# Two weight matrices dequantised in small tiles inside an earlier stage

### What does this kernel compute?

```python
def dequant(q, scales, g):                     # fc1_q (1024, 4096), fc2_q (4096, 1024), int32
    K, N = q.shape
    w = (q.astype(float32) - 128.0).reshape(K // g, g, N) * scales[:, None, :]
    return w.reshape(K, N)

# layer 0, x is (16, 2048, 1024)
x = x + 0.5 * ternary_ffn(layernorm(x))        # stage 1
x = x + linear_attn_block(layernorm(x))        # stage 2: linear attention + an inner FFN (w1, gelu, w2)
x = x + 0.5 * ternary_ffn(layernorm(x))        # stage 3
# layer 1
x = x + 0.5 * quant_ffn(x)                     # stage 4: silu(ln(x) @ dequant(fc1) + b) @ dequant(fc2) ...
x = x + softmax_attn(layernorm(x))             # stage 5
x = x + 0.5 * quant_ffn(x)                     # stage 6
```

### Which lines change?

The two dequantisations leave the preparation. `_deq` becomes a generator that yields after each tile, in a small buffer at the tail of the arena and in tiles of 256 columns (before: 512 for `fc1`, 1024 for `fc2`). In stage 2 some tiles are emitted at chosen points: three ahead of each of the 8 token tiles of the layernorm pass, four ahead of each of the 16 token tiles of the key/value part, and four ahead of each of the 16 tiles of the inner feed-forward block. What is left is emitted at the end of stage 2, followed by a fence. The body of `_deq` is otherwise unchanged.

```diff
+    def pump_side(self, n):
+        while n > 0 and self.side_work:
+            try:
+                next(self.side_work[0])
+                n -= 1
+            except StopIteration:
+                self.side_work.pop(0)
+
+    def drain_side(self):
+        while self.side_work:
+            try:
+                next(self.side_work[0])
+            except StopIteration:
+                self.side_work.pop(0)
+        if self.side_res:
+            self.arena.release_tail(self.side_res)
+            self.side_res = None
...
     def emit_prep(self):
...
-        if 4 in stages or 6 in stages:
-            self._deq(("fc1_p", "fc1s_p", "s_fc1", FC, D, 512))
-            p.fence()
-            self._deq(("fc2_p", "fc2s_p", "s_fc2", DC, FF, 1024))
-            p.fence()
+        self.side_work = []
+        self.side_res = None
         p.fence()
...
-    def _deq(self, which):
+    def _deq(self, which, ar):
         qsrc, ssrc, dst, OC, IC, HIC = which
...
             otoks.append(self.dqs.dma(lambda e, oc=oc, hf=hf, buf=buf: e.dma_start(
                 out=ap[dst][oc, :, hf * HIC:(hf + 1) * HIC],
                 in_=qo[:, buf * HIC:(buf + 1) * HIC])))
+            yield
...
     def emit_ffn(self, cfg):
...
         for t in range(NT):
             col0 = t * TT
             half = t % 2
+            if cfg.get("pump_side"):
+                self.pump_side(4)
...
     def emit_alpha(self, kind, gam=None, bet=None, want_s=False):
...
         for t in range(T // 512):
+            self.pump_side(3)
             qd.append((t, make_gen(t)))
...
     def emit_l0attn(self):
...
+        if 4 in self.stages or 6 in self.stages:
+            HICQ = 256
+            dq_ar = self.arena.reserve_tail([
+                ("qi", [128, 3 * HICQ], I32),
+                ("qf", [128, 2 * HICQ], F32),
+                ("qs", [128, 2 * HICQ], F32),
+                ("qo", [128, 3 * HICQ], BF16),
+            ])
+            self.side_res = dq_ar["_need"]
+            self.side_work.append(self._deq(("fc1_p", "fc1s_p", "s_fc1", FC, D, HICQ), dq_ar))
+            self.side_work.append(self._deq(("fc2_p", "fc2s_p", "s_fc2", DC, FF, HICQ), dq_ar))
         a_toks = self.emit_alpha("l0attn", self.V_G1, self.V_BE1, want_s=True)
...
                 for tt in range(4):
                     col0 = soff + tt * 512
+                    self.pump_side(4)
                     p.wait("sync", p.mm)
...
     def emit_l0attn_inner(self):
...
             "act": ACTF.Gelu, "up_bias": self.V_B1, "h_rms": False,
+            "pump_side": True,
...
+        self.drain_side()
+        self.p.fence()
```

More of the change, by code:

```diff
@@ L140, in __init__, with reserve_tail, release_tail @@
         self.count = 0
+    def reserve_tail(self, specs):
+        self.count += 1
+        need = 0
+        for name, shape, dtype in specs:
+            need = ((need + 63) & ~63) + shape[1] * mybir.dt.size(dtype)
+        need = (need + 63) & ~63
+        self.size -= need
+        out = {}
+        off = self.size
+        for name, shape, dtype in specs:
+            off = (off + 63) & ~63
+            out[name] = self.nc.alloc_sbuf_tensor_at(
+                f"ar{self.count}_{name}", shape, dtype, offset=self.base + off)
+            off += shape[1] * mybir.dt.size(dtype)
+        out["_need"] = need
+        return out
+    def release_tail(self, need):
+        self.size += need
     def layout(self, specs):
@@ L385, in _deq @@
         NB = 3
[L386 to L391, removed]
         qi, qf, qs, qo = ar["qi"], ar["qf"], ar["qs"], ar["qo"]
```

### What did one profiled run look like?

One profiled execution on the slowest core, in us unless ns is written; L12 is line 12 of the kernel. 1 busy time (PEld: TensorE's weight loads), 2 busy tenths in 40 slices (PEclk: granted clock), 3 DMA queues, 4 the chain that ended last, 5 costly groups with the idle time before them and its releaser, 6 DMA issues.

```text
span 15419.8 us, 132255 instructions; the slowest of 8 cores (15296.3 to 15419.8 us)
## 1 busy us (share of the span) xinstructions
PE 9307.7 (60%) x37544; PEld 3990.0 (26%) x37544; DVE 3798.0 (25%) x7519; ACT 3499.8 (23%) x6196; POOL 4.9 (0%) x13
## 2 busy tenths in 40 slices
PE   0000388834443455556788778847767777777887
PEld 0000133321111144444333333321111111113443
DVE  0111112262333321111121232232212122222231
ACT  0321233220000021111333222222413233132221
POOL 0000000000000000000000000000000000000000
PEclk9999999956665588888899899965566555657788
DMA  9424333311111144444333333310010000102334
GB/s 148 136 88 130 112 106 101 97 50 57 40 39 47 40 138 142 143 148 144 101 108 104 92 99 106 109 49 29 17 38 25 29 26 21 34 17 63 101 95 140
DMA packets 692027, 1275.68 MB, mean 83 GB/s; under 512 B 52993, under 2 KB 200833, under 8 KB 688258
## 3 DMA queue, kind: packets, MB, share of 16 engines
q1 hardware_dynamic: 690162, 1233.66, 25.9%
q0 software_dynamic: 1168, 33.56, 1.8%
HBM read 1199.89 MB, written 134.22 MB: 87 GB/s over the span
## 4 chain that ended last, share of the span: by engine, by line
PE 43%; DVE 19%; DMA 18%; ACT 8%; issue 7%; another core or an unknown queue 2%; DVEq 1%; SPq 1%; ACTq 0%
PE pb L751 13%; PE pb L824 7%; PE pb L1396 3%; DMA ar_urng<-s_w 3%; PE pb L1359 3%; DVE ar_zbs L1408 3%; DMA ar_x2t<-s_x 3%; DMA ar_drng<-s_w 2%; PE pb L1427 2%; DMA ar_urng<-s_fc 2%; PE pb L1332 2%; DMA ar_drng<-s_wdn 1%; PE pb L1256 1%; DVE ar_zq L1146 1%
## 5 line engine op out<-in xcount | busy, mean ns | idle before, releaser
L751 PE MATMUL pb<-ar_x2t,ar_urng 128*128 128x512 bf16 (+1 forms) x12288 | 2507.0, 359 | 577.8 <-DMA ar_urng<-s_w 399.7
L824 PE MATMUL pb<-ar_ht,ar_drng 128*128 128x512 bf16 (+1 forms) x12288 | 2514.3, 362 | 402.5 <-DMA ar_drng<-s_w 247.2
L824 PEld LDWEIGHTS pb<-ar_ht,ar_drng 128*128 128x128 bf16 x12288 | 1220.1, 103 | 1642.9 <-issue 894.9
L751 PEld LDWEIGHTS pb<-ar_x2t,ar_urng 128*128 128x128 bf16 x12288 | 1177.6, 101 | 1784.1 <-issue 1045.5
L1374 ACT ACTIVATE ar_pt<-pb,cpoolT 128x512 bf16<-128x512 f32 (+3 forms) x1408 | 1053.3, 748 | 2324.9 <-PE pb L1359 2296.7
L1396 PE MATMUL pb<-ar_pt,ar_vb 128*65 128x512 bf16 (+3 forms) x1408 | 815.7, 579 | 236.5 <-ACT ar_pt L1374 139.9
L462 PE MATMUL pb<-identfT,xres 128*128 128x128 f32 x1536 | 295.0, 361 | 953.2 <-issue 953.2
L761 ACT ACTIVATE ar_ht<-pb,vecsT 128x256 bf16<-128x256 f32 (+1 forms) x1024 | 594.1, 580 | 1171.7 <-PE pb L751 1168.6
L539 PE MATMUL bbk<-identbT,ar_lnT 128*128 128x128 bf16 x1792 | 196.4, 277 | 1012.4 <-DVE ar_lnT L523 450.1
L1359 PE MATMUL pb<-ar_qb,ar_ktb 64*128 64x512 bf16 (+3 forms) x1408 | 773.2, 567 | 17.2 <-DVE ar_qb L1294 17.2
L468 ACT ACTIVATE ar_trash<-pb 128x512 f32<-128x512 f32 x448 | 267.5, 597 | 1551.1 <-PE pb L462 1465.2
(11 more groups left out here) (135 smaller groups left out, 7555.5 us busy)
## 6 DMA issues: line engine op xcount, KB each, us to landing
ar_urng<-s_wup SPq DMA_DIRECT2D x256, 512.0 KB, 3.5
ar_drng<-s_wdn SPq DMA_DIRECT2D x512, 256.0 KB, 3.3
ar_urng<-s_w SPq DMA_DIRECT2D x256, 512.0 KB, 4.0
ar_drng<-s_w SPq DMA_DIRECT2D x512, 256.0 KB, 3.6
ar_urng<-s_fc SPq DMA_DIRECT2D x256, 512.0 KB, 3.5
ar_drng<-s_fc SPq DMA_DIRECT2D x512, 256.0 KB, 3.3
ar_x2t<-s_x SPq DMA_DIRECT2D x64, 1024.0 KB, 5.3
ar_ti<-wup_p SPq DMA_DIRECT2D x64, 512.0 KB, 3.8
```

The costliest lines, as they stand in the source:

```text
L751: e.matmul(pb[bank][:, 0:TT], urng[:, slot * 2048 + (f % 2) * D + k * 128: slot * 2048 + (f % 2) * D + (k + 1) * 128], x2t[:, half * XW + ...
L824: p.ins("tensor", lambda e, slot=slot, f=f, ff_=ff_, bank=bank: e.matmul(pb[bank][:, 0:TT], drng[:, slot * 1024 + f * 128: slot * 1024 + ( ...
```

### What were the times without the change?

| | us |
|---|---|
| median of the timed runs (2) | 15507.99 |
| their range | 15503.6 to 15512.39 |
| the profiled execution's own time | 15421.36 |
| span of its slowest core (core 1) | 15419.8 |
| spans of the eight cores | 15296.3 to 15419.8 |

### What was expected?

The prediction took the kernel, where the change acts, to be bound by latency, not by an engine. Tiles of 1100 us, less 100 hidden and 634 removed, gave +366 us: forecast 15865 us, range 15690 to 16010 us.

### Did it help?

Run time went up by 3.2%.

| | kernel before | kernel after |
|---|---|---|
| median of the timed runs, us | 15517.61 (10 runs) | 15999.11 (11 runs) |
| lowest and highest, us | 15441.92 to 15652.96 | 15901.46 to 16045.4 |
| ratio after / before, 95% interval | | 1.0324 (1.0293 to 1.0354) |

A forecast was written before the change was run, and what follows sets the result against it.

The forecast's parts named there:

- The price of a tile: All 256 narrow dequantisation tiles: 2.7 + 0.35 + 0.43 + 0.9 = about 4.3 us each, 1100 us together.
- The inner feed-forward block: Its 64 tiles stand ahead of the first weight load, about 17 us per block, 275 us, all exposed.
- the 100 us taken off for hiding: Layernorm pass and key/value part: each group's first tile loads while earlier work ends, saving about 100 us.
- The strongest way to a time that isn't slower: All 152 tiles inside stage 2 vanish into waits, only the 447 us drain is paid: 15320 us; within 2% 0.36.

### Why was the prediction right in direction and 100 us short?

The forecast was 15865 us (15508 + 366 is 15874), with a range of 15690 to 16010 us. The measured ratio makes 16010 us of the 15508 it started from, the upper end of that range.

**The main cause.** The change cut the dequantisation into 256 narrow tiles in place of 96 wide ones, and a tile's price falls much less than its width (285 / 32 = 8.9 us at 1024 columns and 349 / 64 = 5.45 us at 512 before, 4.1 to 4.6 us at 256), since it is a chain: load, ScalarE, VectorE, issue of the store, and only then the next load. The move hid none of it. The 256 tiles cost 1103 us (4.3 us each, mean of eight cores) where the old preparation had 637 us: +466 us, or 3.0% of 15508, within the interval of the measured ratio. Three runs show it. With nothing but the tiles narrowed, at their old place, the dequantisation took 1171 us in place of 634 on the slowest core, and the median rose by 402 us. With all the narrow tiles run alone at the end of stage 2 they took 1103 us on the slowest core and the kernel 1.031 of the time before. With the changed kernel's loads issued one tile earlier, and nothing else changed, the tiles cost 649 us and the kernel took 0.998 of the time before. The move with the wide tiles was not run; that the place costs nothing by itself is read from the narrow tiles, which cost about the same at all three places.

**The price of a tile was right, in part by luck.** The prediction took 2.7 us for the load, 0.78 us for the two engines and 0.9 us for the rest, about 4.3 us (the terms add to 4.38), and 1100 us for all; over all places the tiles cost 1103 us. The 104 tiles left for the end of stage 2 took 425 us, 4.1 us each: 2.1 us for the load at the median, 0.6 us less than forecast, 0.42 + 0.43 us for the two engines, and so some 1.1 us for issuing and semaphores. The load was taken too high and the rest too low. The rows for DMA issues in that stretch, kernel after (KB each, median us to landing):

```profile
ar_qi<-fc_p SPq DMA_DIRECT2D x104, 128.0 KB, 2.1
ar_qs<-fc2s_p SPq DMA_DIRECT2D x104, 128.0 KB, 2.1
```

Before, the wide loads of the same tensors took 2.8 and 3.2 us for 256 KB. The Trainium skill, "DMA: Bandwidth & Descriptors", section "Anatomy of one DMA", gives a fixed cost of about 2.0 us and the bytes at 436 GB/s, for another issuing engine's path; by it a 128 KB load takes 2.3 us (an estimate), which the 2.1 us here roughly bear out. For a 512 KB load it gives 3.2 us (an estimate), but the widest loads before, issued two at a time, took 5.1 and 5.8 us; there the measurement decides.

**The inner feed-forward block was right.** 275 us were forecast for its 64 tiles, all exposed, and the block grew by 263 us. The tiles' loads stand ahead of the first weight load on SyncE, and TensorE's wait for up weights grew by 271 us, from 400 to 671.

**The step that failed is the 100 us taken off for hiding.** The prediction said that in the layernorm pass and the key/value part the first tile of a group loads while earlier work ends, and took off 100 us for that. For these 88 tiles it had 88 x 4.3 - 100 = 278 us; they cost 155 + 256 = 411 us. That difference of 133 us, less some 30 us by which the other terms were too high, is the whole gap between the forecast +366 and the +466 that the preparation and the parts of stage 2 add up to. In twelve of the 16 groups of the key/value part the first tile does load early, but its multiply stands in VectorE's queue behind the stage's work, its store waits for the multiply, and the next tile's loads wait for that store's issue. The chain of waits there, kernel after (L453 is a tile's multiply, L459 the issue of its store; the last line is the stage's own load):

```profile
3200.80 0.44 DVE ar_qo L453
...
3201.36 0.33 SPq L459
...
3202.31 2.52 DMA ar_qs<-fc1s_p
...
3206.64 2.43 DMA ar_qs<-fc1s_p
...
3210.88 2.43 DMA ar_qs<-fc1s_p
...
3214.99 5.62 DMA ar_x2t<-s_x
```

Three of four tiles are paid in full, and the stage's own load starts 14.2 us after the first multiply. In the other four groups there is no earlier work to load under: the first tile's loads stand behind the part's two weight loads of 1 MB each, and the stage's own load is issued 25 to 27 us after these, where the kernel before issues it 1.1 us after them. The part as a whole grew by 256 us, 4.0 us per tile: a saving of about 8 us against 64 tiles at the price of those run alone (264 us), not some tens. In the layernorm pass the effect even has the other sign. In six of its eight groups the first tile's load follows the stage's stores of 3 MB in the same queue; one such load took 10.96 us, the next 2.56 us. That makes some 8 us in each of the six groups, and the 24 tiles cost 155 us in place of 24 x 4.1 = 99.

**The strongest way to a time that isn't slower**, that all 152 tiles inside stage 2 vanish into waits (15320 us), failed for the same reason: they cost 674 us. A wait of TensorE for a load isn't room for other transfers if those stand in the same in-order queue ahead of that load; they lengthen the wait.

**The clock isn't the cause.** The granted clock in the inner block, a mean over stretches at 2.4 GHz (1.0) and at 1.2 GHz (0.5), fell from 0.88 to 0.84, but its matmuls were not busier for it (547 + 560 us before, 530 + 553 after): the block waits for weights. In the two profiled executions the unchanged stages differ by another +77 us (mean of eight cores), which goes with a lower granted clock on some cores. Such drops come without the change too: in the profiled execution of the kernel before, in its last stage on two cores (1390 us at 0.83 beside 1342 to 1354 us at 0.91), and with nothing but the tiles narrowed, in stage 1 on four cores (1430 to 1441 us at 0.80 beside 1322 to 1330 us at 0.94 to 0.95). So I don't count them to the change; why they come isn't known. That the timed ratio (about +500 us) lies some 36 us above these +466 us is within its interval and stays open.

### What carries over to other kernels?

Before work is moved under another stage, ask which in-order queue it will share with that stage and what the stage waits for next in that queue: idle engines hide nothing if the moved work's waits stand ahead of the load that ends the idleness. If the move forces smaller tiles, count tiles times the latency of one tile's chain, not bytes. Where one queue issues a tile's store, after waiting for its result, and only then the next tile's loads, issuing the loads one tile earlier is worth more than the place: here the 256 tiles then cost 649 us in place of 1103.

### What did the runs show of the hardware beyond what was expected?

With the tiles run alone, one tile's two loads in flight at a time, a 128 KB load took 2.1 to 2.6 us at the median and the DMA engines moved 72 to 80 GB/s. With the loads issued one tile earlier they moved 141 GB/s, though a single load then took 2.5 to 2.7 us. Right behind stores of 3 MB from the same issuing engine, a 128 KB load took 10.96 us.
